# Attention of an encoder tower: 4 groups of 32 tokens become 16 groups of 8, and the weights are spread with 32x32 block transposes

### What is the reference?

```python
ar = einsum('bhnd,bhmd->bhnm', qr, kr) + einsum('bhnd,bhmd->bhnm', qi, ki)
ai = einsum('bhnd,bhmd->bhnm', qi, kr) - einsum('bhnd,bhmd->bhnm', qr, ki)
mag = sqrt(ar ** 2 + ai ** 2 + 1e-08) * HD ** (-0.5)
w = softmax(mag, axis=-1)
out_r = einsum('bhnm,bhmd->bhnd', w, vr)...   # out_i with vi
attn_r = out_r @ Wo_r.T + bo_r                # attn_i with Wo_i
```

### What was edited?

Groups have 8 tokens x 4 vectors = 32 rows, 16 to a chunk. A score matmul takes 32 rows of q against the 2 x 32 rows of k of the same group and writes 32 partitions x 64 columns; four of them stand side by side in the partitions of a bank, and two heads fill a bank. The mask has 8 columns, and the four banks of a chunk are masked and summed once each. The weights go through one masked product in two halves and eight 32x32 block transposes on DVE into matrices that were cleared once at the start; POOL takes no part in it after the start. The projections store q and k in the new order of rows.

```diff
-            return x.rearrange("p (n g t) -> p g n t", n=N, g=4)
+            return x.rearrange("p (n g t) -> p g n t", n=N, g=16)
...
-        G = P // 32
+        G, TS = 4, 8
+        GROUPS = G * 4
...
-        HEADS = [0, 2, 4, 6, 1, 3, 5, 7]
+        HEADS = [(0, 2), (4, 6), (1, 3), (5, 7)]
...
+            nc.gpsimd.memset(spread[:], 0.0).then_inc(cleared, 1)
...
-            def spread_out(c):
-                pool.wait_ge(turned_done, (c + 1) * 16)
-                for g in range(G):
-                    spread_heads(nc.gpsimd, 1, g).then_inc(spread_high, 1)
...
+                for i, (h, _) in enumerate(HEADS):
+                    dve.wait_ge(pair_done, c * 4 + (i + 1))
+                    nc.vector.tensor_tensor(masked[:, i % 2, :].rearrange("p (a t) -> p a t", t=TS),
+                                            banks[i][:].rearrange("p (a t) -> p a t", t=TS),
+                                            mask[:].unsqueeze(1).to_broadcast([P, 512 // TS, TS]), ALU.mult).then_inc(masked_done, 1)
+                    dve.wait_ge(masked_done, c * 4 + (i + 1))
+                    nc.vector.tensor_reduce(score[:].rearrange("p (h x) -> p h x", h=H)[:, h:h + 3:2, :],
+                                            masked[:, i % 2, :].rearrange("p (h x t) -> p h x t", h=2, t=TS),
                                             AX.X, ALU.add).then_inc(score_done, 1)
...
-                for n in range(N):
-                    for k in range(N):
-                        nc.vector.tensor_copy(turned[32 * k:32 * k + 32, :, n], weight[32 * n:32 * n + 32, :, k]).then_inc(turned_done, 1)
-                dve.wait_ge(turned_done, (c + 1) * 16)
-                for g in range(G):
-                    spread_heads(nc.vector, 0, g).then_inc(spread_low, 1)
+                for hh in range(2):
+                    half = slice(H * G // 2 * hh, H * G // 2 * (hh + 1))
+                    nc.vector.tensor_tensor(apart[:, half, :].rearrange("p a (n t) -> p (a n) t", n=N),
+                                            weight[:, half, :].rearrange("p a n -> p (a n)").unsqueeze(2).to_broadcast([P, H * G // 2 * N, TS]),
+                                            mask[:].unsqueeze(1).to_broadcast([P, H * G // 2 * N, TS]), ALU.mult).then_inc(apart_done, 1)
+                for hh in range(2):
+                    half = slice(H * G // 2 * hh, H * G // 2 * (hh + 1))
+                    dve.wait_ge(apart_done, c * 2 + (hh + 1))
+                    for of in range(4):
+                        part = slice(32 * of, 32 * of + 32)
+                        nc.vector.transpose(spread[part, half, part], apart[part, half, :]).then_inc(spread_done, 1)
...
+                    for k, h in enumerate(heads):
+                        for g in range(G):
+                            for of in range(4):
+                                rows, part = slice(P * g + 32 * of, P * g + 32 * of + 32), slice(32 * of, 32 * of + 32)
+                                to = slice(256 * k + 64 * g, 256 * k + 64 * g + 64)
+                                mm = nc.tensor.matmul(banks[i][part, to].rearrange("p (w r) -> p w r", w=2),
+                                                      q[:, h, rows], kk[:, h, :, rows], start=True, stop=True)
+                            if g % 2 and (i, k, g) != (3, 1, 3):
+                                between(4 * i + 2 * k + g // 2)
                     mm.then_inc(pair_done, 1)
-                    between(i)
+                between(15)
```

More of the change, by code:

```diff
@@ L738, in by_group @@
         def by_group(x):
-            return x.rearrange("p (n g t) -> p g n t", n=N, g=4)
+            return x.rearrange("p (n g t) -> p g n t", n=N, g=16)
         def grouped(x, buf, comp, k):
-            return x[:, buf, comp, k, :].rearrange("p (g n t) -> p g n t", n=N, g=4)
+            return x[:, buf, comp, k, :].rearrange("p (g n t) -> p g n t", n=N, g=16)
         AO, DO, SL, ST, MM = 8, 16, 8, 16, 6
@@ L912, in attention @@
         masked = m.sb("masked", [P, 2, 512])
-        mask = m.sb("mask", [P, 32])
+        mask = m.sb("mask", [P, TS])
         score = m.sb("score", [P, H * G * 8])
@@ L919, in attention @@
         weight = m.sb("weight", [P, H * G, N])
-        turned = m.sb("turned", [P, H * G, N])
-        spread = m.sb("spread", [P, 8, 512])
+        apart = m.sb("apart", [P, H * G, 32])
+        spread = m.sb("spread", [P, H * G, P])
         b_col = m.sb("b_col", [P, 2, DT])
@@ L932, in attention @@
         pair_done, masked_done, score_done = m.sem("pair_done"), m.sem("masked_done"), m.sem("score_done")
-        step, mag_done, exp_done, turned_done = m.sem("step"), m.sem("mag_done"), m.sem("exp_done"), m.sem("turned_done")
+        step, mag_done, exp_done, apart_done = m.sem("step"), m.sem("mag_done"), m.sem("exp_done"), m.sem("apart_done")
         sum_done = m.sem("sum_done")
-        spread_low, spread_high, av_done, o_hi_done, o_lo_done = m.sem("spread_low"), m.sem("spread_high"), m.sem("av_done"), m.sem("o_hi_done"), m.sem("o_lo_done")
+        spread_done, cleared = m.sem("spread_done"), m.sem("cleared")
+        av_done, o_hi_done, o_lo_done = m.sem("av_done"), m.sem("o_hi_done"), m.sem("o_lo_done")
         wo_done, out_done = m.sem("wo_done"), m.sem("out_done")
@@ L953, in load @@
                 if waits:
-                    sp.wait_ge(pair_done, c * 16)
+                    sp.wait_ge(pair_done, c * 4)
                 for half in range(2):
@@ L979, in chunks @@
                 tail()
[L981 to L990, removed]
         @block.gpsimd
@@ L995, in _ @@
             nc.gpsimd.memset(mask[:], 0.0).then_inc(mask_done, 1)
+            nc.gpsimd.memset(spread[:], 0.0).then_inc(cleared, 1)
             pool.wait_ge(mask_done, 1)
-            for n in range(N):
+            for n in range(P // TS):
                 if n:
                     pool.wait_ge(mask_done, n + 1)
-                nc.gpsimd.affine_select(out=mask[:], in_=mask[:], compare_op=ALU.not_equal, fill=1.0, base=-32 * n,
-                                        pattern=[[-1, 32]], channel_multiplier=1).then_inc(mask_done, 1)
-            pool.wait_ge(mask_done, 5)
-            def spread_out(c):
-                pool.wait_ge(turned_done, (c + 1) * 16)
-                for g in range(G):
-                    spread_heads(nc.gpsimd, 1, g).then_inc(spread_high, 1)
-            chunks(pool, spread_out, spread_out)
+                nc.gpsimd.affine_select(out=mask[:], in_=mask[:], compare_op=ALU.not_equal, fill=1.0, base=-TS * n,
+                                        pattern=[[-1, TS]], channel_multiplier=1).then_inc(mask_done, 1)
         @block.scalar
@@ L1034, in outputs @@
                     for f in range(4):
-                        nc.scalar.activation(stage[:, comp, f, :].rearrange("p (n g t) -> p n g t", n=N, g=G),
-                                             banks[4 - 4 * comp + f][:].rearrange("p (g n t) -> p n g t", n=N, g=G), ACT.Identity,
+                        nc.scalar.activation(stage[:, comp, f, :].rearrange("p (n g t) -> p n g t", n=N, g=GROUPS),
+                                             banks[4 - 4 * comp + f][:].rearrange("p (g n t) -> p n g t", n=N, g=GROUPS), ACT.Identity,
                                              bias=b_col[:, comp, f:f + 1]).then_inc(out_done, 1)
@@ L1063, in _ @@
         def _(dve):
-            dve.wait_ge(mask_done, 5)
+            dve.wait_ge(mask_done, 1 + P // TS)
+            dve.wait_ge(cleared, 1)
             def scores(c):
[L1067 to L1074, removed]
+                for i, (h, _) in enumerate(HEADS):
[6 more added lines that the diff above has]
+                                            masked[:, i % 2, :].rearrange("p (h x t) -> p h x t", h=2, t=TS),
                                             AX.X, ALU.add).then_inc(score_done, 1)
@@ L1078, in softmax @@
                 b = c * STEPS
-                dve.wait_ge(score_done, c * 16 + 16)
+                dve.wait_ge(score_done, c * 4 + 4)
                 nc.vector.tensor_tensor(square[:], score[:], score[:], ALU.mult).then_inc(step, 1)
@@ L1132, in scores @@
             def scores(c, between):
[L1134 to L1140, removed]
-                        pe.wait_ge(o_lo_done, c * 16 + (2 * i - 6))
[L1142 to L1145, removed]
+                for i, heads in enumerate(HEADS):
+                    if i % 2 == 0:
+                        pe.wait_ge(q_landed[heads[0] % 2], (c + 1) * (6 * 16))
+                    if type(c) is not int:
+                        pe.wait_ge(o_lo_done, c * 16 + (2 * i - 6))
+                    for k, h in enumerate(heads):
[7 more added lines that the diff above has]
+                                between(4 * i + 2 * k + g // 2)
                     mm.then_inc(pair_done, 1)
-                    between(i)
+                between(15)
             def values(c):
@@ L1152, in values @@
                     pe.wait_ge(out_done, c * 8 + 4)
```

(12 more changed lines are left out.)

### Where does the old version spend its time?

The page is one execution under the profiler, slowest core; times in us unless marked ns, Lnnn a source line. Parts: engine busy times, 40 slices in busy tenths (PEclk is TensorE's granted clock), DMA queues, the critical chain, the costliest instruction groups (busy, mean ns, idle before and its releaser), DMA issues. The chain is left out here.

```text
span 3113.5 us, 34372 instructions
## 1 busy us (share of the span) xinstructions
PE 2796.4 (90%) x12152; PEld 2285.7 (73%) x12152; DVE 1951.3 (63%) x2603; ACT 1096.0 (35%) x1567; POOL 656.7 (21%) x648
## 2 busy tenths in 40 slices
PE   7999899999997999799999967999978777767788
PEld 6888688888886888688888856777756656656666
DVE  5477867653787666422222128989838999898254
ACT  3333553234344632222111112333433433333354
POOL 1120113021201130000000000110146666666100
PEclk9999899999999999899999988999989889988899
DMA  8974479887845696443333449999551111122431
GB/s 278 214 221 152 122 189 247 283 234 180 239 158 126 165 254 223 157 188 135 135 151 144 163 142 203 233 226 204 151 183 34 47 40 35 41 98 94 150 108 41
DMA packets 207204, 497.36 MB, mean 160 GB/s; under 512 B 20530, under 2 KB 88114, under 8 KB 193012
## 3 DMA queue, kind: packets, MB, share of 16 engines
q1 hardware_dynamic: 179040, 376.05, 38.8%
q0 software_dynamic: 20848, 71.65, 12.6%
q10 hardware_dynamic: 7204, 48.24, 3.8%
HBM read 372.15 MB, written 98.57 MB: 151 GB/s over the span
## 5 line engine op out<-in xcount | busy, mean ns | idle before, releaser
L51 PE MATMUL enc_acc<-enc_b_hi,enc_w_hi 128*128 128x512 f32 x1792 | 704.3, 393 | 47.7 <-DVE enc_w_lo L574 23.9
L52 PE MATMUL enc_acc<-enc_b_lo,enc_w_hi 128*128 128x512 f32 x1792 | 700.9, 391 | 0.0
L53 PE MATMUL enc_acc<-enc_b_hi,enc_w_lo 128*128 128x512 f32 x1792 | 700.7, 391 | 0.0
L574 DVE TENSOR_TENSOR enc_w_lo<-enc_w_raw,enc_w_hi 128x1024 fp32r<-128x1024 f32 x224 | 299.8, 1339 | 379.2 <-ACT enc_w_hi L454 379.1
L454 ACT ACTIVATE enc_w_hi<-enc_w_raw 128x1024 fp32r<-128x1024 f32 x224 | 236.7, 1058 | 600.4 <-PE enc_acc L53 486.9
L51 PEld LDWEIGHTS enc_acc<-enc_b_hi,enc_w_hi 128*128 128x128 f32 x1792 | 338.9, 189 | 122.1 <-issue 38.6
L52 PEld LDWEIGHTS enc_acc<-enc_b_lo,enc_w_hi 128*128 128x128 f32 x1792 | 339.1, 189 | 71.3 <-issue 1.0
L53 PEld LDWEIGHTS enc_acc<-enc_b_hi,enc_w_lo 128*128 128x128 f32 x1792 | 338.7, 189 | 71.0
L51 PE MATMUL sup_bank<-sup_w_hi,sup_a_hi 128*128 128x512 f32 x512 | 217.3, 424 | 116.6 <-POOL sup_a_lo L1382 95.8
L424 POOL DMA_DIRECT2D enc_w_raw<-in_w_enc x88 | 76.1, 864 | 814.5 <-DMA enc_w_raw<-in_w_enc 807.8
L856 DVE TENSOR_SCALAR proj_stage_d<-proj_acc,proj_b_col 128x512 f32<-128x512 f32 x64 | 43.6, 744 | 289.0 <-PE proj_acc L53 289.0
(11 more groups left out here) (189 smaller groups left out, 5075.0 us busy)
## 6 DMA issues: line engine op xcount, KB each, us to landing
enc_w_raw<-in_w_enc SPq DMA_DIRECT2D x296, 512.0 KB, 4.6
enc_w_raw<-in_w_enc POOLq DMA_DIRECT2D x88, 512.0 KB, 7.4
qkv<-proj_stage_d SPq DMA_DIRECT2D x32, 1024.0 KB, 3.9
attn_kk<-qkv SPq DMA_DIRECT2D x64, 512.0 KB, 17.7
enc_block<-enc_block POOLq DMA_DIRECT2D x48, 512.0 KB, 12.7
qkv<-proj_stage_a ACTq DMA_DIRECT2D x24, 1024.0 KB, 3.9
proj_s_raw<-s SPq DMA_DIRECT2D x18, 1024.0 KB, 7.6
sup_a_raw<-attn SPq DMA_DIRECT2D x68, 256.0 KB, 3.2
```

The lines of the kernel that those rows point to most:

```text
L51: nc.tensor.matmul(out, ah, bh, start=first, stop=False)
L52: nc.tensor.matmul(out, ah, bl, start=False, stop=False)
L53: return nc.tensor.matmul(out, al, bh, start=False, stop=last)
L574: nc.vector.tensor_tensor(w_lo[:, n % WS], in_slot(raw_index(g, p, i)), w_hi[:, n % WS].bitcast(F32), ALU.subtract).then_inc(w_lo_done, 1)
```

### How fast was the old version?

| what | value |
| --- | --- |
| time, median of 3 runs | 3118.96 us (3118.81 to 3120.14) |
| the profiled execution | 3115.25 us, span 3113.5 us |
| PE busy / DVE busy / ACT busy / POOL busy over the span | 2796.4 / 1951.3 / 1096.0 / 656.7 us |
| attention, first score matmul to last output eviction | 1861.9 to about 2269 us |
| score matmuls L1144 in the trace | 512 of 128x256, median 379 ns, two for each in the program |
| mean DMA in 1862 to 2268 us | 201 GB/s |

### What was predicted before the run?

With DVE relieved, PE (about 45 us a chunk) and DMA (at least about 44.5) were to bound attention. Saving 14 us over 7 chunks plus some 6 in the first from 3119 gave 3100 us, 8 in 10 between 3075 and 3145.

### Faster or slower?

Run time went down by 0.7%.

The changed kernel takes 3096.97 us (median of 4 runs, 3093.79 to 3101.52) against 3118.89 us: a ratio of 0.993, 95% interval 0.9918 to 0.9943, or 22 us. The profiled execution took 3094.87 us with a span of 3093.0 us, 20.5 us less than before. Attention gains a little more than that: its last output eviction starts 23.0 us earlier (2245.4 against 2268.4 us), and the blocks behind it give 2.5 us back.

What follows compares the result with a forecast made beforehand.

Steps and rivals of the forecast that it cites:

- The time and its two terms: Attention: 2 us saved in each of 7 chunks, 14 us, plus some 6 us in the first; about 20 off 3119.
- The 6 us of the first chunk: First attention chunk: its scores are paced by DVE, so relieving DVE saves some 6 us there.
- VectorE no longer binds: Steady attention chunk: with fewer masks, sums and spreading passes DVE needs roughly 32 us, down from 43.7, and stops setting the pace.
- my own terms: DVE per chunk: masks and sums 22 to 5.5 us; 16 products of 0.47 us and 16 copies out; two products, eight transposes in.
- TensorE's small matmuls: Attention scores on PE: starts go by columns, 0.054 us at 64, so 256 cost the same 13.7 us as 64 before.
- DMA as the limit: Steady attention chunk: DMA at a share of 0.95 allows no less than about 44.5 us.
- TensorE's term: Steady attention chunk: PE sheds about 2 us of waits, loses some at shape changes, and needs about 45 us.
- The strongest way to the other side: PE scores: small matmuls cost at least 0.11 us, 256 cost 29 us, kernel about 3200 us; slower by over 0.2% overall: 0.26.

### Why the prediction held, and where its sum did not

**The main cause.** The change took work off VectorE (43.3 to 25.6 us a chunk) and off TensorE's score matmuls, and both were needed. With VectorE's 16 mask passes a chunk put back the kernel took 3119.4 us, and with the 32 old score matmuls in the place of the small ones 3118.9 us, the time of before in either case; with both reliefs it takes 3097.0 us. A steady chunk went from 47.6 to 45.1 us, and the second chunk's softmax comes 6.3 us earlier. The gain ends there because the loads of q and k hold the chunk: with 3 MB of some 10 MB a chunk left out the changed kernel took 3029.2 us at 36.3 us a chunk, while the same cut in the kernel before changed nothing (3118.6 us).

**The time and its two terms.** The forecast was 3100 us, from 2 us in each of 7 steady chunks and 6 us in the first. Measured were 2.5 us in each of six steps (15.1 us) and 6.3 us before them, 21.4 us together. The 6 us of the first chunk were put down to VectorE pacing its scores; in the runs both reliefs count there. The reciprocal of the first chunk's softmax starts at 1892.3 us before and at 1885.7 us with the change, at 1890.5 us with the old score matmuls put back and at 1896.7 us with the mask passes put back.

**VectorE no longer binds.** This held. I counted 32 us of work a chunk; it is 25.6 us. The 32 does not follow from my own terms: 43.7 us of before, less 16.5 for masks and sums, 7.5 for products and 3.0 for copies, plus 6.5 for what comes instead, make about 23. A block transpose costs 0.70 us (0.65 assumed). The spreading itself gained little: 6.9 us a chunk on VectorE against (38.2 + 18.0) / 6 = 9.4 us before; the masks and sums went from 22 us to 5.5 us. What the new spreading alone is worth was not run; it stood in every run of the changed kernel.

**TensorE's small matmuls: the step that failed.** I took the distance of starts to go by columns, 0.054 us for 64 columns, so that the small score matmuls of a chunk (256 records in the trace, two for each matmul) would cost the same 13.7 us as the large ones (64 records), and a chunk about 45 us on TensorE. Measured are 0.0139 us in the mean, a quarter of 0.054. In the single records at full clock the starts stand in groups of four, about 0.007 us apart within a group and 0.056 us from one group to the next: the time that I took for one holds four. I read this as matmuls of different 32-partition strips running side by side. 256 records are 3.6 us, and TensorE's own work in a chunk is 36.3 us, as the run with fewer loads shows. The Trainium skill, "TensorEngine Tiling (Array Packing)", section "Tiling Modes", says that different tiles can load weights and multiply in parallel, and the trace agrees with these 0.0139 us. It also says there that a change of the tiling mode drains the engine. The trace fits that: at full clock a small score matmul starts 0.32 to 0.33 us after the output matmul before it, where a large one in the kernel before started 0.23 us after it, as output matmuls do among themselves.

**DMA as the limit: right, for a reason that was only half seen.** The prediction set DMA's floor at 44.5 us from a share of 0.95, beside TensorE's 45, and so the sum came out although TensorE's term was almost 9 us too high. That the time came out is in part luck: TensorE's term was too high, and DMA's happened to stand near the place where the loads hold the chunk; with 3 MB of them left out the kernel gained 90 us and not 22. Nor was 44.5 us a floor: 0.95 of the row's 48 us is 45.6, and the same bytes went through in 42.9 us a chunk when part of them was asked for earlier. Two things make the 45.1 us. The loads are asked for at the end of a chunk's scores and the odd heads' k lands about 36 us later; the odd half of the scores then takes 9 to 10 us, part of it at the low clock that follows the wait. And the volume sets a length of its own: with the loads of the even heads allowed after two of the four banks, which asked for them some 7 us ahead of the end of the scores, the chunk took 42.9 us, with the DMA engines busy without a break (3083.6 us). The 8.8 us between TensorE's own 36.3 us and the chunk's 45.1 us went into its wait for k (6.8 us a chunk in the mean of five; almost none before) and into slower matmuls behind it (busy for 37.9 us and not 36.0).

**Why neither relief alone shows.** Before, three limits stood within 3 us of each other: TensorE busy for 45.0 us of 47.6, VectorE for 43.3, and the load of k landing just when it was needed. Lifting one moved the kernel onto the next. With VectorE alone relieved (the old score matmuls put back), TensorE reached the odd heads early, waited 3.2 us for k and paid again at the lower clock: 48.9 us a chunk. With TensorE alone relieved (the mask passes put back), it waited for banks that VectorE frees: 48.2 us a chunk. There the added passes also stood in front of the freeing of each bank, so how much is VectorE's work and how much its place was not separated.

**The strongest way to the other side.** That small matmuls would cost no less than 0.11 us, the shortest distance of before, was refuted by a factor of eight.

### What carries over to other kernels?

Where the busy times of two engines and the DMA share all stand above 0.9 of a stage, look for the chain that each of them closes: here a relief of one was worth nothing, and a relief of two was worth the distance to the third, 2.5 us a chunk. A product of which only diagonal blocks are wanted is cheap as 32-row matmuls into four partition strips, here a quarter of the time on TensorE for all scores of a chunk (3.6 for 13.7 us) and a quarter of the eviction passes. When compute gets shorter in a stage that prefetches only after its last use, ask first when the load is asked for: here a wait moved from the last to the second of four banks gave 13 us more, though a queue that was busy with other loads let the request out only some 7 us earlier.

### What did the runs show of the hardware that I had not expected?

- The records of fp32 matmuls with 32 columns of weights and 64 columns of data, which go round four partition strips, start 0.0139 us apart in the mean, weight loads included; 128 wide and with twice the columns it was 0.11 us.
- A wait of 7.2 us on PE costs more than itself: the granted clock is 0.50 for the 5 us behind it, and output matmuls start 0.43 us apart and not 0.23. Over the six steps the changed kernel's mean clock is 0.92; without the wait, in the run with 3 MB a chunk less of k loaded, it is 1.00, and PE's busy time for the same matmuls falls from 37.9 to 36.0 us a chunk.
- The DMA engines are not at one rate when they are full: in the changed kernel they moved 209 GB/s at a share of 1.06 while mostly q and k came in, and 230 GB/s at 0.98 over whole chunks; in the run with the earlier loads it was 239 GB/s at 1.03. What sets the rate of the q and k loads was not tried.
